# Linear attention by pairs of heads, with the values projected in token layout and the first rows' recurrence moved beside the last four units

**Trace summary.** One profiled execution on the slowest core, in us unless ns is written; L12 is line 12 of the kernel. 1 busy time (PEld: TensorE's weight loads), 2 busy tenths in 40 slices (PEclk: granted clock), 3 DMA queues, 4 the chain that ended last, 5 costly groups with the idle time before them and its releaser, 6 DMA issues.

```text
span 1400.0 us, 21497 instructions
## 1 busy us (share of the span) xinstructions
PE 1325.2 (95%) x6940; PEld 785.1 (56%) x6940; DVE 1004.2 (72%) x1862; ACT 661.1 (47%) x1198; POOL 294.7 (21%) x212
## 2 busy tenths in 40 slices
PE   5999999998999999999999999999995769999997
PEld 2556656665566566656656666665653435555553
DVE  6776776766676867677776767666679567888763
ACT  3634344342434343434434343434353458888754
POOL 2201111010101010111101010101027444555540
PEclk9999999999999999999999999999997889999999
DMA  5001121111101010101111010000000010111000
GB/s 203 1 24 60 38 79 53 47 60 38 45 23 45 25 58 22 45 22 45 39 36 45 22 45 7 30 7 30 23 31 30 16 45 17 44 45 46 31 16 30
DMA packets 14437, 55.03 MB, mean 39 GB/s; under 512 B 2112, under 2 KB 2112, under 8 KB 12096
## 3 DMA queue, kind: packets, MB, share of 16 engines
q1 hardware_dynamic: 14400, 54.55, 11.2%
HBM read 50.35 MB, written 4.19 MB: 39 GB/s over the span
## 4 chain that ended last, share of the span: by engine, by line
PE 76%; DVE 11%; issue 5%; ACT 4%; POOL 2%; DVEq 0%; DMA 0%; POOLq 0%; ACTq 0%; SPq 0%
PE bank L356 15%; PE bank L357 14%; PE bank L358 14%; PE bank L425 4%; PE bank L427 4%; PE bank L426 4%; PE bank L534 3%; PE bank L535 3%; PE bank L407 2%; PE bank L391 2%; PE bank L415 1%; DVE w_hi L948 1%; PE bank L404 1%; DVE bb L1207 1%; POOL den L1481 1%
## 5 line engine op out<-in xcount | busy, mean ns | idle before, releaser
L356 PE MATMUL bank<-x_hi,w_hi 128*128 128x512 f16 x1024 | 391.0, 382 | 7.9 <-DVE w_lo L951 5.5
L357 PE MATMUL bank<-x_lo,w_hi 128*128 128x512 f16 x1024 | 389.6, 381 | 0.0
L358 PE MATMUL bank<-x_hi,w_lo 128*128 128x512 f16 x1024 | 389.4, 380 | 0.0
L1426 POOL TENSOR_TENSOR sq_sum<-sq_sum,o_sq 128x512 f32<-128x512 f32 x64 | 103.4, 1615 | 832.9 <-ACT o_sq L676 832.9
L996 DVE TENSOR_TENSOR resid<-resid,bank 128x512 f32<-128x512 f32 x256 | 173.2, 686 | 83.7 <-PE bank L427 82.0
L356 PEld LDWEIGHTS bank<-x_hi,w_hi 128*128 128x128 f16 x1024 | 100.8, 98 | 136.1 <-issue 41.4
L358 PEld LDWEIGHTS bank<-x_hi,w_lo 128*128 128x128 f16 x1024 | 100.5, 98 | 121.6 <-issue 1.7
L357 PEld LDWEIGHTS bank<-x_lo,w_hi 128*128 128x128 f16 x1024 | 100.8, 98 | 93.1 <-issue 1.4
L1002 DVE SCALAR_TENSOR_TENSOR gated<-g_t,bank 128x512 f32<-128x512 f32 x64 | 44.0, 687 | 131.2 <-PE bank L407 131.2
L425 PE MATMUL bank<-wo_hi,u_hi 128*128 128x512 f32 x256 | 125.5, 490 | 2.9 <-DVE resid L996 1.4
L671 ACT ACTIVATE v_t<-bank,dq 128x512 f32<-128x512 f32 x64 | 44.0, 687 | 175.7 <-PE bank L358 175.7
(11 more groups left out here) (160 smaller groups left out, 2531.1 us busy)
## 6 DMA issues: line engine op xcount, KB each, us to landing
w_raw<-w_ffn SPq DMA_DIRECT2D x32, 512.0 KB, 3.3
raw<-w_heads SPq DMA_DIRECT2D x15, 1024.0 KB, 4.8
raw<-w_heads SPq DMA_DIRECT2D x17, 256.0 KB, 2.8
x_in<-x_rows SPq DMA_DIRECT2D x8, 512.0 KB, 3.9
val<-ctx_t SPq DMA_DIRECT2D x8, 512.0 KB, 3.2
out<-y_out SPq DMA_DIRECT2D x8, 512.0 KB, 2.6
resid<-x_t SPq DMA_DIRECT2D x3, 1024.0 KB, 8.4
resid<-x_t SPq DMA_DIRECT2D x4, 256.0 KB, 4.0
```

The source lines that it names most:

```text
L356: mm(PJ[j % 2][:, :], a, c, start=kt == 0, stop=False)
L357: mm(PJ[j % 2][:, :], a, d, start=False, stop=False)
L358: last = mm(PJ[j % 2][:, :], b, c, start=False, stop=kt == KT - 1)
L1426: g_.tensor_tensor(sq_sum[:, g, :], sq_sum[:, g, :], o_sq[:, :], ALU.add).then_inc(sq_added, 1)
```

**Timings so far.**

| what | before |
|---|---|
| time, median of 3 (lowest to highest) | 1404.68 us (1402.61 to 1405.2) |
| profiled execution: its time, its span | 1402.29 us, 1400.0 us |
| TensorE (PE) busy | 1325.2 us, 95% of the span |
| VectorE (DVE), ScalarE (ACT), GpSimd (POOL) busy | 1004.2, 661.1, 294.7 us |
| mean granted TensorE clock | 0.982 |
| chain that ended last, by engine | PE 76%, DVE 11%, issue 5%, ACT 4%, POOL 2% |
| one unit, first projection at 600.06 us to the next unit's at 615.98 us | 15.92 us |
| last `turn_v` begins; first matmul of the feed-forward (L534) | 1051.02 us; 1089.44 us |
| first matmul of the feed-forward behind the last long PE wait of row 0 (L534) | 1151.82 us |

**Task.**

```python
def attn(x):                                   # 2 sequences of 1024, blocks of 64
    q, k, v = split(silu(x @ Wqkv.T))
    # decayed linear attention: scores within a block plus a carried state
    out = rmsnorm_over_all_heads(out) * norm_w
    return (sigmoid(x @ Wg.T) * out) @ Wo.T
def xattn(k, v):                               # one recurrence per channel along 256 steps
    y_t = (e1 * aa + e2 * v_t) / (e1 * bb + e2)
x = layernorm(x + attn(x))
x = layernorm(x + xattn(x, ctx))
x = layernorm(x + bitlinear(gelu(bitlinear(x, w_fc)), w_proj))   # ternary weights
```

**Patch.**

- A unit is one head of a pair and one token group; the group is the outer of the two loops inside a pair, and there are 8 pairs of 8 units. Split Q, K and gate weights have two buffers, one for each head of the pair.
- V of both heads of the pair is projected with the tokens as the stationary side (`project_v`, 24 matmuls of 256 columns in each unit), for the token group after the current one, into bank 5; ScalarE's Silu writes it to `v_all`. `turn_v`, `v_t` and `v_r` are gone, and of the copies only `v_hi` stays.
- Norms, recurrence and second norm of row 0, the states of row 1 and the input sum of row 2 stand between the parts of units 3 to 7 of the last pair; the last unit's scores, mix and outputs stand between the first matmuls of row 0, which then runs like the other rows.
- Tiles are laid out anew in SBUF, and `t1` and `t2` share the buffers of `ek1` and `ek2`. Ternarising is spread over 16 units of 4 pairs.

```diff
+            def project_v(g, i, to, fresh=False):
+                if fresh:
+                    pe.wait_ge(x_lo_ok, KT * g + KT)
+                for t in (2 * i, 2 * i + 1):
+                    o = (t % 2) * 2 * DH
+                    c = slice(t * P, (t + 1) * P)
+                    for kt in range(KT):
+                        a, b = x_hi[g][:, kt, c], x_lo[g][:, kt, c]
+                        e, f = wv_hi[:, :, kt, :], wv_lo[:, :, kt, :]
+                        mm(to[:, o:o + 2 * DH], a, e, start=kt == 0, stop=False)
+                        mm(to[:, o:o + 2 * DH], a, f, start=False, stop=False)
+                        last = mm(to[:, o:o + 2 * DH], b, e, start=False, stop=kt == KT - 1)
+                last.then_inc(v_projected, 1)
...
-            def turn_v(u):
-                pe.wait_ge(evacuated, PROJ * u + V + 1)
-                wait(pe, v_ready, u)
-                for t in range(KT):
-                    last = nc.tensor.transpose(VT[:, t * P:(t + 1) * P], v_t[:, t * P:(t + 1) * P], ident[:, :])
-                last.then_inc(v_turned, 1)
...
+            def unit(p, t, first_pair=False, last_pair=False):
...
+                project(u, p, t, Q, first_pair)
...
+                if last_pair and t == 7:
+                    pe.wait_ge(masked, 2 * u)
+                    turn_back(0, 2, SC)
...
+                project(u, p, t, K, first_pair)
...
+                if last_pair and t in (4, 5):
+                    pe.wait_ge(masked, 2 * u)
+                    turn_x1(t - 4, SC)
                 if lag1:
+                    mix(u - 1, (t - 1) % PER_PAIR)
...
+                if last_pair and t == 7:
+                    turn_x2(0, 0)
+                project(u, p, t, G, first_pair)
...
+                    project_v((g + 1) % GROUPS, i, VB, first_pair and t < 6)
+                if last_pair and t == 7:
+                    column_sums()
...
             def row(b, s, first=False, next_row=True, second_row=True):
+                U = UNITS
                 for f in range(4):
                     fc(b, 0, f)
+                    if first and f == 1:
+                        mix(U - 1, PER_PAIR - 1)
+                    if first and f >= 2:
+                        output(U - 1, PAIRS - 1, 1, 2 * f - 4)
+                        output(U - 1, PAIRS - 1, 1, 2 * f - 3)
```

VectorE's part of units 3 to 7 of the last pair, in the same way:

```diff
+                if last_pair and t in (4, 5):
+                    early_input_norm(t - 4)
+                if last_pair and t == 7:
+                    second_stats(0, SC)
+                    bb_states(1)
+                    root = second_shift(0)
+                    fc_scale(0, root)
...
+                if last_pair and t == 6:
+                    aa_states(0)
+                    input_sum(2)
...
+                if last_pair and t == 3:
+                    mean_squares(0, 1)
+                    dve.wait_ge(rms_ok, 1)
+                    input_sum(0)
+                if last_pair and t == 4:
+                    input_sum(1)
+                if last_pair and t == 5:
+                    dve.wait_ge(states0, 1)
+                    bb_states(0)
+                if last_pair and t == 6:
+                    shift(NX, 2)
+                    correct(0, 0)
+                    correct(0, 1)
+                if last_pair and t == 7:
+                    scale_columns()
+                    split_x2(0)
```

More of the change, by code:

```diff
@@ L23 @@
 BT = SEQ // P
-PROJ = 4
-UNITS = HEADS * GROUPS
+PROJ = 3
+PAIRS = HEADS // 2
+PER_PAIR = 2 * GROUPS
+UNITS = PAIRS * PER_PAIR
 CHUNKS = 16
@@ L243, in first_keys, with bounds_v, bounds_w @@
             return t[:, :].rearrange("p (b j) -> p b j", b=2)[:, :, 0:P]
+        def bounds_v(p):
+            return 3 if isinstance(p, int) and p == 0 else 3 * p + 2
+        def bounds_w(p, i):
+            return 3 * p + 3 + i
         def wait(eng, s, value):
@@ L293, in _, with load_pair @@
[L293 to L307, removed]
+            def load_pair(p, h, after_unit):
+                sp.wait_ge(wsplit, 2 * PROJ * p + 2 * PROJ)
+                load_w(h[0])
+                for t in range(PER_PAIR - 1):
+                    after_unit(t)
+                    if t == 2:
+                        sp.wait_ge(wo_split, 2 * p + 2)
+                        load_v(h[0], h[1])
+                sp.wait_ge(wv_split, p + 2)
+                load_wo(h[0], h[1])
+                sp.wait_ge(wsplit, 2 * PROJ * p + 3 * PROJ)
+                load_w(h[1])
+                after_unit(PER_PAIR - 1)
@@ new lines, in magnitude_chunk, with tern_chunk @@
+            def magnitude_chunk(p, t, chunk):
+                load_ffn(abs_ok, PER_PAIR * (p - 1) + t + 1, chunk)
+            load_pair(0, (2, 3), lambda t: None)
+            load_pair(1, (4, 5), lambda t: magnitude_chunk(1, t, t + 1))
+            load_pair(2, (6, 7), lambda t: magnitude_chunk(2, t, (PER_PAIR + t + 1) % CHUNKS))
+            def tern_chunk(p, t):
+                c = 4 * p - 13 + t
+                if t in range(*TERN_UNITS) and c < CHUNKS:
+                    load_ffn(terned, c, c)
@@ L309, in load_rows @@
+            for p in range(*TERN_PAIRS):
+                load_pair(p, (2 * p + 2, 2 * p + 3), lambda t: tern_chunk(p, t))
             def load_rows(b):
@@ L359, in project @@
+                    mm(bk[:, :], a, d, start=False, stop=False)
+                    last = mm(bk[:, :], b, c, start=False, stop=kt == KT - 1)
                 last.then_inc(projected, 1)
-            def x_bound(g):
-                pe.wait_ge(xmax_ok, KT if g == 0 else KT + g)
[L364 to L369, removed]
-                mm(XB, ones[:, :], xmax[:, g, :], start=True, stop=True).then_inc(xbound_ok, 1)
@@ L444, in turn_x1, with column_sums @@
                 last.then_inc(x1_turned, 1)
-            def unit(h, g, lag1=True, lag2=True, fresh=False, final=False, turn=False, next_x=False, next_w=False):
-                u = GROUPS * h + g
-                before2 = h if g >= 2 else h - 1
+            def column_sums():
+                pe.wait_ge(terned, CHUNKS)
+                pe.wait_ge(rms_in_ok, 2)
+                for k in range(FT):
+                    c = KT * INNER + k * HID
+                    last = mm(VB[:, :], ones16[:, :], tern[:, c // CW, c % CW:c % CW + HID],
+                              start=k == 0, stop=k == FT - 1)
+                last.then_inc(col_done, 1)
@@ L455, in unit @@
-                    scores(u - 1, 1)
-                if final:
-                    pe.wait_ge(sq_added, UNITS - 3)
-                    pe.wait_ge(v_ready, UNITS - 2)
-                    square_totals(0, 1)
-                project(h, g, Q, fresh)
-                if turn:
+                    if t == 0:
+                        pe.wait_ge(winv_ok, bounds_w(p, 0))
+                    elif t == 1:
+                        pe.wait_ge(winv_ok, bounds_w(p, 1))
+                    elif t == 6 and not last_pair:
+                        pe.wait_ge(winv_ok, bounds_v(p + 1))
@@ L481, in unit @@
-                project(h, g, G)
-                if final:
-                    pe.wait_ge(rms_in_ok, 1)
-                turn_v(u)
-            pe.wait_ge(ident_ok, 1)
-            w_bound(0, 0, 1)
-            x_bound(0)
-            for g in range(GROUPS):
-                unit(0, g, g >= 1, g >= 2, fresh=True, next_x=g < GROUPS - 1, next_w=g == GROUPS - 1)
-            with pe.Fori(1, ABS_HEADS + 1) as h:
-                for g in range(GROUPS):
-                    unit(h, g, next_w=g == GROUPS - 1)
@@ L495, in _ @@
-            pe.wait_ge(abs_two_ok, 1)
-            pe.wait_ge(masked, 2 * (GROUPS * (ABS_HEADS + 1) - 1))
-            mm(SC[0][:, 0:2], ones[:, :], abs_two[:, :], start=True, stop=True).then_inc(gamma_ok, 1)
-            pe.wait_ge(thr_ok, 6)
-            with pe.Fori(ABS_HEADS + 1, HEADS - 1) as h:
-                for g in range(GROUPS):
-                    unit(h, g, next_w=g == GROUPS - 1)
-            for g in range(GROUPS):
-                unit(HEADS - 1, g, final=g == GROUPS - 2, turn=g == GROUPS - 1)
@@ L505, in turn_back @@
-            def turn_back(b, keys):
+                    output(u - 2, pb, i, 0, t in (2, 3))
+                    output(u - 2, pb, i, 1)
+                project(u, p, t, K, first_pair)
+                if first_pair and t == 0:
+                    w_bound(3, V, V + 1, (winv_ok, 2))
+                if first_pair and t in (1, 2, 4):
+                    x_bound(t // 2 + 1, (masked, 2 * u))
+                if lag2:
+                    output(u - 2, pb, i, 2)
+                    output(u - 2, pb, i, 3)
@@ L506, in turn_back, with pair @@
+                if last_pair and t == 7:
+                    column_sums()
+            def pair(p, first_pair=False, last_pair=False):
+                for t in range(PER_PAIR):
+                    unit(p, t, first_pair, last_pair)
+            def turn_back(b, keys, to):
                 pe.wait_ge(r_ok, 2 * b + 2)
@@ L527, in fc @@
                     pe.wait_ge(xql_ok, n + 1)
```

(117 more changed lines are left out.)

795 lines of the change are left out of this document (429 added, 366 removed).

**Predicted.** TensorE was taken to bound the attention. Gains of 28 (transposes), 4 (head boundaries) and 28 (idle time, low clock), less 5 (new V) and 5 (start), made 50 us: 1404.7 to 1355 us, range 1338 to 1378.

**Outcome.** Change in run time: -1.6%.

The kernel after takes 1382.32 us (median of 4 runs, 1378.42 to 1385.28) against 1404.47 us of before beside it: a ratio of 0.984, 95% interval 0.981 to 0.987, so 1.6% faster. The forecast of 1355 us, with 1338 to 1378, was too low. The profiled execution took 1380.38 us, its span is 1378.7 us.

What follows compares the result with a forecast made beforehand.

Steps and rivals of the forecast that it cites:

- TensorE sets the time of the attention, and the transposes lie on its path at 0.44 us a unit: 28 us: Attention units: removing V's four transposes saves 0.44 us a unit on TensorE, 28 us in 64 units.
- V in 256-column matmuls costs 5 us more: V projection: 24 matmuls of 256 columns replace 12 of 512; nothing more at 0.108 each, 18 us at 0.12; 5 taken.
- The feared way to 1490 us: V projection: stationary loads not hidden, 0.2 us a matmul instead of 0.108, adding 141 us; slower overall was given 0.08.
- The waits at head boundaries go with the second buffer, 4 us gained: Head boundaries: waits for split weights, 5.5 us over the kernel, should mostly go with a second buffer, gaining 4 us.
- The start gets 5 us longer: Kernel start: both heads' V and then the second head's weights must be split early, costing 5 us.
- 28 us come back of the idle time and the low clock behind the attention: Between 1040 and 1160 us: moving VectorE's recurrence and norm work regains 28 of 36 us idle and about 8 lost to low clock.
- the wait for the numerator, 8.7 us: Between 1040 and 1160 us: TensorE's longest wait for the numerator, cited for its waiting on recurrences of rows 0 and 1.

**Why the prediction was wrong.**

The main cause of the measured outcome, 1382.3 us in place of 1404.5: the change gains about 27 us by dropping the transposes of V, less what the new V costs, and about 22 us of idle time and low clock between the end of the attention and the second row; but 21 us of that are given back at the boundaries of the new pairs, by two small faults of order and place in TensorE's program that the idea doesn't need, and about 7 us at the start. With the matmul on the weights' bound moved behind the gate projection, TensorE's second loop written out, and row 0's chain put ahead of an addition on GpSimd, the kernel took 1351.5 us in place of 1382.3 (ratios to the kernel before 0.962 and 0.984).

Point by point:

- *TensorE sets the time of the attention, and the transposes lie on its path at 0.44 us a unit: 28 us.* Right. A plain unit went from 15.91 to 15.49 us, 27 us in 64 units. The kernel before with three of the four transposes left out had units of 15.58 us, 0.33 less, which is three quarters of 0.44. But it gained 14.7 us where 20 were expected, as each head's last unit stayed at 16.5 us: TensorE waited there for the split of the next head's weights, 9.6 us in all in place of 5.5. So with one weight buffer a quarter of this gain would be lost.
- *V in 256-column matmuls costs 5 us more.* The size was off: 24 of them take 2.62 us and the twelve of 512 columns took 2.59, so 2 us in all, which are in the 27 us. The load of another stationary tile each time is hidden. The feared way to 1490 us, by loads that aren't hidden, didn't come about: a matmul costs 0.109 us from start to start.
- *The waits at head boundaries go with the second buffer, 4 us gained.* This is the step that failed. The old waits went, but units 8 to 55 took 779.06 us where they took 778.17 before, though each plain unit is 0.42 us shorter: 48 x 0.42 + 0.9 = 21 us were lost, where 4 should have been gained. With the two faults below mended the same units took 754.88 us, so the faults cost 24 us, and the going of the old waits gave 3 of the 4 us. The forecast looked at whether VectorE has time for the splits in each unit, which it has, and not at the order in the two queues.
  - One part is a small matmul that needs the maxima of the second head's weights. It stood in TensorE's queue 1.7 us ahead of the moment at which VectorE, done with outputs and K, had them, once a pair. Moved behind one projection, it waited no more, and units 8 to 55 took 12.8 us less: six waits of 1.7 us with what hung on them, and about 2 us of low clock in unit 24 (granted clock 0.84 there with the wait, 0.92 without; in other runs with the wait the low clock fell elsewhere).
  - The other part is TensorE's instructions. The new loop body has eight units, 1622 instructions, and the second loop's lies so that it touches 8 blocks of 256 instructions; behind each branch back they were loaded again and TensorE waited 1.7 to 2.0 us and again 0.9 to 1.4 us. With the loop written out units 8 to 55 took 12.4 us less, 10.7 of them at the three branches. Moved by 96 instructions, the same body lost its waits, and the first loop, which by the move touched 8 blocks, got them (units 15 and 16 went from 33.5 to 40.4 us, low clock included). A loop of eight units in the kernel before, 1498 instructions in 7 blocks, had neither loads nor waits, so it isn't the number of units.
- *The start gets 5 us longer.* Nearly right: the first eight units took 8.4 us more. Of these 5.2 are work on V that is now done ahead and is missing at the end, and 8 x 0.42 = 3.4 us of gain are in the figure, so the cost of the start itself is 8.4 - 5.2 + 3.4 = 6.6 us, and 7.5 to 8.4 in the profiles of four further kernels with the same start.
- *28 us come back of the idle time and the low clock behind the attention.* Right in kind, too large by 6 us. From unit 56 to the end the kernel took 0.5 + 17.5 + 12.6 = 30.6 us less; without the 5.2 us that moved to the start and the 3.4 us of the units' own gain, 22 us. The 11.8 us wait in row 1 went as a whole. It stood on ScalarE's `hid` and was longer than the wait for the numerator, 8.7 us, which the forecast named. No run takes these 22 us apart, so that they come from the moved recurrence is argued from the stretches alone. A new wait of 14.2 us in the last unit is the rest: row 0's chain stood on GpSimd behind an addition that wasn't ready. With the chain ahead of it the wait was 10.6 us and the time from the last unit to row 1 was 3.6 us shorter; from the numerator's start to the end of its last part there are still 14.1 us, and they begin only 1 us before TensorE runs out of work.

The terms as measured: 27 - 6.6 + 22 - 21 = 21 us, the difference of the spans. With 25 us between the forecast +4 and the measured -21 at the boundaries, that one term is nearly the whole miss. In the kernel with the three edits the terms come out, from the spans, at 27 for the transposes less the new V, +3 at the boundaries, -8 at the start and +27 at the end, together 48 in the profiled executions, where 23, +4, -5 and +28 were forecast. That its 1351.5 us lie so near to 1355 is thus luck in part: V's cheap matmuls make up for the dearer start.

**What to carry to other kernels.**

When units are regrouped, go through each engine's queue at the new boundary, instruction by instruction: a cheap instruction that stands too early holds up everything behind it, however much free time the engines have on average. Count a long loop's instructions in blocks of 256 and see how many the body touches, at its real place; one instruction too far cost some 3 us a turn here, and writing the loop out or moving it cured it. When work is taken off the engine that sets the time, look at what its boundary units wait for, or they keep their old length: here one unit in four did with a single weight buffer.

**What the runs showed of the hardware.**

- TensorE kept loop bodies that touch 7 blocks of 256 instructions, with no loads on queue 8 in later turns; a body that touched 8 (1622 instructions, 6.3 blocks long) was loaded again in each turn, 9 loads of 16 KB in 130 us, and TensorE waited about 3 us behind the branch. The same body showed both, by its place alone; in one case a single instruction lay in the eighth block. The Trainium skill ("Runtime: NRT & Kernel Launch", Instruction fetch mechanics) says that instructions come in 16 KiB blocks and that TensorE holds 128 KiB of them, which makes 8 such blocks, an estimate; 7 kept beside one being loaded would fit that, but no run shows what the eighth is for. It also says that a taken branch whose target isn't in the current window of two pages has to fetch it; here branches back over 7 blocks fetched nothing, and the measurement decides.
- With the loop written out, 16 KB of instructions were loaded every 21 us or so, and the waits of TensorE behind the branches were gone.
- 194 waits on one semaphore, 96 instructions in the program, held TensorE from 4.66 us, when the semaphore came up, to 15.17 us: 10.5 us for all, 0.05 us for a wait and 0.11 for an instruction.
- VectorE and GpSimd slowed each other when both read SBUF: two sums on VectorE took 3.48 us in place of 1.38, nearly all of it in the second, which took 2.83 us and ended 0.55 us behind GpSimd's operation beside it.
